# Another order of the preparation in a latent-attention kernel, with loads on semaphores of their own

### What is the reference?

```python
y = layernorm(x)                                   # x: 2 x 1024 x 128
nq, ckv = rms(y @ w_cq, g_q), rms(y @ w_ckv, g_kv) # 96 and 32 columns
k_rope = rope((y @ w_krope) / 16)                  # 64 columns, one for all 16 heads
q  = [nq @ w_dq_nope, rope(nq @ w_dq_rope)]
a1 = attn(q, [ckv @ w_dk_nope, k_rope], ckv @ w_dv, causal=True)
idx = sort(top_k(y @ w_imp, 32)); sel = y[idx]
a2 = attn(q, rope(sel @ w_selk), sel @ w_selv, causal=False)
a3 = attn(q, rope(y @ w_wink), y @ w_winv, causal=True)
g  = softmax(mean(y @ w_gate))
x  = x + (g[0] * a1 + g[1] * a2 + g[2] * a3) @ w_proj
x  = x + two_layers_of_local_attention_and_gelu(layernorm(x))
```

### What does the change do?

All of it lies in the preparation, but for the loads of `wselv` and `wselk`, which are issued at the start of the attention.

- Loads: the sync queue issues all four chunks of `x`; the scalar queue issues `ident`, `wlat` and the three weights to be turned. `wlat`, the three, `wwinv` and `wk` each have a semaphore of their own (the three share one).
- TensorE: the latents' products come ahead of the turning of the weights.
- VectorE: the statistics of chunks 2 and 3, and the normalisation of chunk 2, lie between the copies of the latents; the casts of the masks come after these; the last value copy goes to ScalarE.
- ScalarE: the squares come ahead of `wqnT`; `wkh` comes after `yTh` and the first value copy.
- GpSimd: its subtractions wait for `zk`.

```diff
--- before.py
+++ after.py
@@ -134,16 +134,15 @@
         block = ctx.enter_context(nc.Block())
         x_v = ins["x"].rearrange("(t p) c -> p t c", p=P)
         w_proj = ins["w_proj"]
-        small = [(wlat[:], ins["w_lat"]), (cosn[:], ins["cos_keys"]), (cols[:], ins["cols"]), (kx1[QK:, :], ins["key_rows"]),
-                 (causal[:], ins["causal"]), (wqn[:], ins["w_dq_nope"]), (wdk[:], ins["w_dk_nope"]), (wdv[:], ins["w_dv"])]
-        first = [(wwinv[:], ins["w_winv"]), (wk[:], ins["w_wink"].rearrange("c h d -> c (h d)"))]
+        turning = [(wqn[:], ins["w_dq_nope"]), (wdk[:], ins["w_dk_nope"]), (wdv[:], ins["w_dv"])]
+        small = [(cosn[:], ins["cos_keys"]), (cols[:], ins["cols"]), (kx1[QK:, :], ins["key_rows"]), (causal[:], ins["causal"])]
         weights = [
             (wq[:, :, 0:QK], ins["w_q"]), (K["cs"][0:ROPE], ins["cos_slots"]),
             (K["res"][:], ins["x_own"].rearrange("(t p) c -> p t c", p=P)),
             (late["wproj4"][:], w_proj.rearrange("(g p) c -> p g c", p=P)),
 
             (wp[32:64, :, :], w_proj.rearrange("(h d) c -> d h c", d=VD)), (wp[96:128, :, :], w_proj.rearrange("(h d) c -> d h c", d=VD)),
-            (late["iota"][:], ins["iota"]), (late["cs2"][:], ins["cos_ranks"]), (late["wselk"][:], ins["w_selk"]), (late["wselv"][:], ins["w_selv"]),
+            (late["iota"][:], ins["iota"]), (late["cs2"][:], ins["cos_ranks"]),
         ]
         SMALL, WEIGHTS = 16 * len(small), 16 * len(weights)
 
@@ -152,12 +151,12 @@
 
         @block.sync
         def _(sp):
-            for c in range(2):
+            for c in range(4):
                 sp.dma_start(x[:, chunk(c), :], x_v[:, chunk(c), :]).then_inc(S(f"x_loaded{c}"), 16)
             for dst, src in small:
                 sp.dma_start(dst, src).then_inc(S("small_loaded"), 16)
-            for dst, src in first:
-                sp.dma_start(dst, src).then_inc(S("first_loaded"), 16)
+            sp.dma_start(wwinv[:], ins["w_winv"]).then_inc(S("value_weights_loaded"), 16)
+            sp.dma_start(wk[:], ins["w_wink"].rearrange("c h d -> c (h d)")).then_inc(S("key_weights_loaded"), 16)
             for dst, src in weights:
                 sp.dma_start(dst, src).then_inc(S("weights_loaded"), 16)
             sp.wait_ge(S("weights_loaded"), WEIGHTS)
@@ -190,20 +189,26 @@
                 statistics(c)
             for c in range(2):
                 normalise(c)
-            for c in range(2, 4):
-                statistics(c)
+            statistics(2)
+
+            def latents_out(g):
+                dve.wait_ge(S("lat_full"), g + 1)
+                dve.tensor_copy(z[:, 2 * g:2 * g + 2, :], ps[:, 2 + g, :].rearrange("p (e n) -> p e n", e=2)[:, :, QL:QL + LAT]).then_inc(S("lat_copied"), 1)
+
+            latents_out(0)
+            statistics(3)
+            latents_out(1)
+            normalise(2)
+            for g in range(2, KT // 2):
+                latents_out(g)
+            for j in range(QT):
+                t = KT - QT + j
+                dve.tensor_copy(zq[:, j, :], ps[:, 2 + t // 2, BANK // 2 * (t % 2):BANK // 2 * (t % 2) + QL]).then_inc(S("latq_copied"), 1)
             dve.wait_ge(S("small_loaded"), SMALL)
             dve.tensor_scalar(gqs[:], cols[0:QL, 0:1], float(QK) ** -0.5, None, ALU.mult).then_inc(S("gqs"), 1)
             dve.tensor_copy(K["causalr"][:], causal[:]).then_inc(S("masks"), 1)
             dve.wait_ge(S("ident_loaded"), 16)
             dve.tensor_copy(K["identr"][:], ident[:]).then_inc(S("masks"), 1)
-
-            for g in range(KT // 2):
-                dve.wait_ge(S("lat_full"), g + 1)
-                dve.tensor_copy(z[:, 2 * g:2 * g + 2, :], ps[:, 2 + g, :].rearrange("p (e n) -> p e n", e=2)[:, :, QL:QL + LAT]).then_inc(S("lat_copied"), 1)
-            for j in range(QT):
-                t = KT - QT + j
-                dve.tensor_copy(zq[:, j, :], ps[:, 2 + t // 2, BANK // 2 * (t % 2):BANK // 2 * (t % 2) + QL]).then_inc(S("latq_copied"), 1)
 
             dve.wait_ge(S("squares"), 1)
             dve.tensor_reduce(ssq[:, 0:KT], sqk[:], AX.X, ALU.add).then_inc(S("ssq"), 1)
@@ -228,8 +233,6 @@
             dve.wait_ge(S("weightsT"), 1)
             dve.wait_ge(S("diag_zero"), 3)
             for n, dst in enumerate((wdk_diag, late["wdv_diag"])):
-                if n:
-                    normalise(2)
                 for r in range(4):
                     rows = slice(32 * r, 32 * r + 32)
                     dve.tensor_copy(dst[rows, :, rows], ps[rows, 6, P * n:P * (n + 1)].rearrange("p (g d) -> p g d", g=QUADS)).then_inc(S("diag"), 1)
@@ -239,8 +242,6 @@
                 keys = slice(BANK * c, BANK * (c + 1))
                 dve.wait_ge(S("kH1"), c + 1)
                 dve.tensor_tensor(K["kL1"][:, keys], kx1[0:QK, keys], K["kH1"][0:QK, keys].bitcast(F32), ALU.subtract).then_inc(S("kL1"), 1)
-            dve.wait_ge(S("v_full"), KT)
-            dve.tensor_copy(V[:, KT - 1, :], ps[:, 7, :]).then_inc(S("last_values"), 1)
 
         @block.gpsimd
         def _(pool):
@@ -254,6 +255,7 @@
             pool.affine_select(out=late["tri"][:], in_=late["tri"][:], pattern=[[1, P]], compare_op=ALU.is_ge, fill=0.0, base=0,
                                channel_multiplier=-1).then_inc(S("tri"), 1)
 
+            pool.wait_ge(S("zk"), 1)
             pool.wait_ge(S("wkh"), 1)
             pool.tensor_tensor(K["wkl"][:, 0:H * QK], wk[:], K["wkh"][:, 0:H * QK].bitcast(F32), ALU.subtract).then_inc(S("wkl"), 1)
             for c in range(2):
@@ -272,8 +274,9 @@
         @block.scalar
         def _(act):
             act.dma_start(ident[:], ins["ident"]).then_inc(S("ident_loaded"), 16)
-            for c in range(2, 4):
-                act.dma_start(x[:, chunk(c), :], x_v[:, chunk(c), :]).then_inc(S(f"x_loaded{c}"), 16)
+            act.dma_start(wlat[:], ins["w_lat"]).then_inc(S("latent_weights_loaded"), 16)
+            for dst, src in turning:
+                act.dma_start(dst, src).then_inc(S("turning_loaded"), 16)
             act.preload_act_table_set("natural_log_exp_and_others")
 
             def inverse_root(x, ln, done, name, nth):
@@ -297,20 +300,20 @@
                 act.activation(yT[:, BANK * g:BANK * (g + 1)], ps[:, g, :], ACT.Copy).then_inc(S("yT"), 1)
             for c in range(2, 4):
                 root_of_variance(c)
-            act.wait_ge(S("weightsT"), 1)
-            act.activation(wqnT[:].rearrange("p g l -> p (g l)"), ps[:, 7, 0:QUADS * QL], ACT.Copy).then_inc(S("wqnT"), 1)
-            act.wait_ge(S("first_loaded"), 16 * len(first))
-            act.activation(K["wkh"][:, 0:H * QK], wk[:], ACT.Copy).then_inc(S("wkh"), 1)
             act.wait_ge(S("lat_copied"), KT // 2)
             act.activation(sqk[:], z[:, :, 0:KVL], ACT.Square).then_inc(S("squares"), 1)
             act.wait_ge(S("latq_copied"), QT)
             act.activation(sqq[:], zq[:], ACT.Square).then_inc(S("squares"), 1)
-            values_out(0)
+            act.wait_ge(S("weightsT"), 1)
+            act.activation(wqnT[:].rearrange("p g l -> p (g l)"), ps[:, 7, 0:QUADS * QL], ACT.Copy).then_inc(S("wqnT"), 1)
             act.wait_ge(S("msq"), 2)
             inverse_root(msq[:], ln_msq[:], rrms[:], "rrms", 0)
             for c in range(2):
                 keys = slice(BANK * c, BANK * (c + 1))
                 act.activation(K["yTh"][:, keys], yT[:, keys], ACT.Copy).then_inc(S("yTh"), 1)
+            values_out(0)
+            act.wait_ge(S("key_weights_loaded"), 16)
+            act.activation(K["wkh"][:, 0:H * QK], wk[:], ACT.Copy).then_inc(S("wkh"), 1)
             for t in range(1, EARLY):
                 values_out(t)
             act.wait_ge(S("small_loaded"), SMALL)
@@ -326,7 +329,7 @@
 
             act.wait_ge(S("abs_full"), 1)
             act.activation(wq[:, :, QK:], ps[0:QL, 2, :].rearrange("l (h j) -> l h j", j=KVL), ACT.Copy).then_inc(S("wq"), 1)
-            for t in range(EARLY, KT - 1):
+            for t in range(EARLY, KT):
                 values_out(t)
 
         @block.tensor
@@ -339,14 +342,7 @@
                 if t % CH == CH - 1:
                     mm.then_inc(S("yT_full"), 1)
 
-            pe.wait_ge(S("small_loaded"), SMALL)
-            for n, w in enumerate((wdk, wdv)):
-                for g in range(QUADS):
-                    pe.transpose(ps[:, 6, P * n + KVL * g:P * n + KVL * (g + 1)], w[:, P * g:P * (g + 1)], ident[0:KVL, 0:KVL])
-            for g in range(QUADS):
-                mm = pe.transpose(ps[:, 7, QL * g:QL * (g + 1)], wqn[:, P * g:P * (g + 1)], ident[0:QL, 0:QL])
-            mm.then_inc(S("weightsT"), 1)
-
+            pe.wait_ge(S("latent_weights_loaded"), 16)
             for t in range(KT):
                 if t % CH == 0:
                     pe.wait_ge(S("yT"), t // CH + 1)
@@ -355,9 +351,17 @@
                 if t % 2:
                     mm.then_inc(S("lat_full"), 1)
 
+            pe.wait_ge(S("turning_loaded"), 16 * len(turning))
+            for n, w in enumerate((wdk, wdv)):
+                for g in range(QUADS):
```

(11 more changed lines are left out.)

### What does the profiler show before the change?

One profiled execution on the slowest core, in us unless ns is written; L12 is line 12 of the kernel. 1 busy time (PEld: TensorE's weight loads), 2 busy tenths in 40 slices (PEclk: granted clock), 3 DMA queues, 4 the chain that ended last, 5 costly groups with the idle time before them and its releaser, 6 DMA issues. The chain is left out here.

```text
span 497.1 us, 8398 instructions; the slowest of 8 cores (489.2 to 497.1 us)
## 1 busy us (share of the span) xinstructions
PE 447.6 (90%) x2818; PEld 327.4 (66%) x2818; DVE 356.7 (72%) x712; ACT 278.6 (56%) x580; POOL 298.5 (60%) x276
## 2 busy tenths in 40 slices
PE   1688989889999999999999999999988897888896
PEld 1456769666776767766776767766765654774486
DVE  6594885788778877778778778678512269949974
ACT  2365223554673664664755745646524357888964
POOL 1230113967888888887887888888868392004210
PEclk9979975999999999999999999999989899999998
DMA  7950000000000000051000000000000120001000
GB/s 189 190 118 3 1 2 0 2 0 2 1 0 2 1 1 23 1 171 59 5 6 0 7 5 2 7 6 0 7 6 1 55 46 8 1 2 31 23 1 16
DMA packets 14252, 12.46 MB, mean 25 GB/s; under 512 B 4758, under 2 KB 11936, under 8 KB 14148
## 3 DMA queue, kind: packets, MB, share of 16 engines
q1 hardware_dynamic: 13012, 11.35, 9.8%
q10 hardware_dynamic: 1200, 0.59, 0.5%
HBM read 10.38 MB, written 0.20 MB: 21 GB/s over the span
## 5 line engine op out<-in xcount | busy, mean ns | idle before, releaser
L846 POOL TENSOR_TENSOR psum<-psum,pr 128x712 f32<-128x712 f32 (+1 forms) x96 | 142.1, 1481 | 12.2 <-ACT pr L773 1.9
L880 DVE TENSOR_REDUCE mneg<-ps 128x1 f32<-128x768 f32 (+2 forms) x96 | 102.9, 1086 | 38.2 <-PE ps L601 38.1
L773 ACT ACTIVATE pr<-ps 128x712 f32<-128x712 f32 (+2 forms) x128 | 88.8, 694 | 66.2 <-PE ps L619 63.7
L827 POOL TENSOR_TENSOR kLw<-kx,kHw 96x1024 fp32r<-96x1024 f32 x16 | 38.5, 2409 | 30.7 <-ACT kHw L759 23.1
L617 PE MATMUL ps<-qL,kH 96*128 96x356 f32 (+1 forms) x128 | 49.1, 383 | 2.1 <-ACT mT L764 1.0
L635 PE MATMUL ps<-pr,cN 128*32 128x356 f32 (+2 forms) x256 | 48.7, 445 | 0.0
L635 PE MATMUL ps<-pr,V 128*32 128x356 f32 (+2 forms) x256 | 48.7, 445 | 0.0
L617 PEld LDWEIGHTS ps<-qL,kH 96*128 96x128 f32 x128 | 24.6, 193 | 31.8 <-issue 26.6
L619 PE MATMUL ps<-qH,kHw 98*128 98x356 f32 (+1 forms) x128 | 41.2, 322 | 0.0
L619 PE MATMUL ps<-qH,kH 98*128 98x356 f32 (+1 forms) x128 | 41.1, 321 | 0.0
L617 PE MATMUL ps<-qL,kHw 96*128 96x356 f32 (+1 forms) x128 | 41.0, 321 | 0.0
(11 more groups left out here) (292 smaller groups left out, 1155.4 us busy)
## 6 DMA issues: line engine op xcount, KB each, us to landing
wqkv<-in_w_qkv SPq DMA_DIRECT2D x1, 1536.0 KB
f_vO<-f_vN SPq DMA_DIRECT2D x10, 128.0 KB, 2.3
wk<-in_w_wink SPq DMA_DIRECT2D x1, 768.0 KB, 10.7
wselk<-in_w_selk SPq DMA_DIRECT2D x1, 768.0 KB, 6.1
w<-in_w SPq DMA_DIRECT2D x1, 682.0 KB
wq<-in_w_q SPq DMA_DIRECT2D x1, 576.0 KB, 12.7
x<-in_x SPq DMA_DIRECT2D x2, 256.0 KB, 4.8
x<-in_x ACTq DMA_DIRECT2D x2, 256.0 KB, 7.6
```

The lines of the kernel that those rows point to most:

```text
L773: act.activation(pr[(KT * u + i) % NPR][:, :, lo:], pair(k)[:, :, lo:NQ], ACT.Exp).then_inc(free[k], 1)
L827: pool.tensor_tensor(kLw[u % KEYS_AHEAD][:], kx[0:QK, :], kHw[u % KEYS_AHEAD][0:QK, :].bitcast(F32), ALU.subtract).then_inc(S("kLw_done"), 1)
L846: pool.tensor_tensor(psum[u % 2][:, :, lo:], psum[u % 2][:, :, lo:], tile[:, :, lo:], ALU.add).then_inc(S("summed"), 1)
L880: dve.tensor_reduce(mneg[:, QT * a + j:QT * a + j + 1], pair(k)[:, :, 0:w], AX.XY, ALU.max, negate=True).then_inc(free[k], 1)
```

### How long did it take before?

| | us |
|---|---|
| median of 3 runs | 496.74 (495.66 to 496.95) |
| the profiled execution's own time | 498.87 |
| its span, slowest core (core 6) | 497.1 |
| spans of the other seven cores | 489.2 to 493.5 |
| preparation, to the end of TensorE's last matmul there (core 6) | 37.7 |
| TensorE busy, core 6 | 447.6 (90%) |
| VectorE, ScalarE, GpSimd busy, core 6 | 356.7, 278.6, 298.5 |
| mean granted TensorE clock, core 6 and the others | 0.962 and 0.969 to 0.990 |

### What was expected?

Dependencies and the engines' own order, not throughput, were taken to set the preparation's end; 496.7 - 5.3 = 491.4, with 0.2 allowed for displaced work, gave 491.6 us, range 488.8 to 494.6.

### Did it help?

Change in run time: -0.93%.

| | before | after |
|---|---|---|
| median of all timed executions, us | 496.85 | 491.6 |
| undisturbed executions, us | 495.66 to 496.95, median 496.74 | 490.93 to 492.25, median 490.95 |
| ratio after to before | | 0.9907, 95% interval 0.9886 to 0.9928 |
| profiled execution: its own time | 498.87 | 490.93 |
| span of the slowest core | 497.1 (core 6) | 488.9 (core 2) |

One execution of each kernel in the medians was disturbed (537.06 and 526.57 us) and the ratios leave such ones out, but two profiles of experiments further down (subtractions early, last value copy) are of executions in which cores 4 and 5 had a low clock, so their single rows are shown of core 0. The change is worth about 4.6 us (0.93% of 496.85, with the interval 3.6 to 5.7); the two medians of three executions each lie 5.8 us apart.

A forecast was written before the change was run, and what follows sets the result against it.

The forecast's parts named there:

- The latents start 4.3 us earlier: TensorE in the preparation: with the latents' weights on their own semaphore and turning afterwards, latents start near 11.6, not 15.95.
- Beside GpSimd's subtractions VectorE loses about 4.3 us ahead of `zk`: VectorE in the preparation: one eight-column multiply loses 2.2 us and two rotation terms 1.07 each while GpSimd subtracts.
- The change holds the subtractions back until `zk` stands: GpSimd in the preparation: its subtractions come only after zk, forecast near 22 us, sparing VectorE about 4.3 us.
- The key transposes start 5.3 us earlier, near 26.2 instead of 31.49: TensorE in the preparation: the sixth value product ends near 26.2 us, and only then do the key transposes start.
- What follows keeps its 6.2 us, and the value copy moved to ScalarE hides under the fillers: Preparation's tail: 6.2 us kept, ending near 32.4; the moved copy's 0.6 us hides under the fillers' 2.41.
- The last normalisation may wait behind GpSimd, off TensorE's path: VectorE in the preparation: its last normalisation may wait behind GpSimd, off TensorE's path by some tenths.
- The selected weights land in about 7 us: Loads issued near 33 us: 1 MB, needed past 60, lands in about 7 us, ahead of the candidates' small transfer.
- The way to the other side, a longer low clock in the attention's ramp: Clock, 75 to 87 us: a longer dip costs the slowest core 6 us or more, time near 498; slower given 0.04.
- 0.2 allowed: Whole kernel: 0.2 us added for the displaced work, taking the sum from 491.4 to 491.6 us.

The follow-up runs named there:

- subtractions early: Changed kernel with GpSimd subtracting yT's two parts once ScalarE has rounded yT, then the keys' weights, with no wait for zk; 494.12 us, ratio to the kernel before 0.9942.
- last value copy: Kernel before with only the last value copy moved from VectorE to ScalarE; ratio to the kernel before 0.9992 [0.9958, 1.0026].

### Why the prediction came out as it did

The forecast was 491.6 us, 5.1 below the 496.7 that it started from. The measured median is 491.6, with three of four executions at 490.93 to 492.25, and the ratio of the times, 0.9907, puts the gain at 4.6 us (3.6 to 5.7). The total held; the steps behind it didn't all hold, and two misses of opposite sign stood in it.

The main cause. The attention starts 4.5 us earlier on the mean core (35.45 to 30.95 us) and the rest, 455.6 us against 456.3, keeps it. Three things add up to the 4.5. The key transposes on TensorE stand behind `zk` (the normalised and rotated latents of the keys, which VectorE makes) and behind the sixth value product. Before, VectorE's work on `zk`, slowed by GpSimd's subtractions, came last on six of the eight cores. With one wait added in the kernel before, which holds the subtractions back until `zk` is done, the transposes started at 26.69 us instead of 28.35, 1.7 earlier. From there on the value products are what they wait for. These start 1.6 us earlier in the changed kernel (17.8 instead of 19.4 us), since the latents start 3.8 us earlier (15.41 to 11.65: they no longer wait for the last of eight loads nor stand behind the turning), and the transposes start at 24.85, another 1.8 earlier. The last 1.0 us comes from behind the transposes.

None of these parts is worth its share alone. With the latents' earlier start taken out of the changed kernel (loads and TensorE's order as before) the attention started at 35.35 and the time was 0.9982 [0.9963, 1.0002] of that before: practically everything was gone, in part because TensorE's value products there wait for `wqnT` (the turned query weights), which ScalarE in its new order makes after the latents' squares. With the loads and TensorE's order alone changed in the kernel before the ratio was 1.0006 [0.9980, 1.0031]: nothing was won, since ScalarE had `wkh` (the rounded weights of the window keys) ahead of the squares and waited up to 4.14 us for its load, and GpSimd stood in the rotation again. With GpSimd's subtractions early again in the changed kernel the attention started 2.3 us later and the time was 0.9942 of that before. With only the subtractions held back in the kernel before, the time was 1.0053 [1.0034, 1.0073] of it: the conflict went into VectorE's last normalisations and held the end of the preparation.

Point by point:

- "The latents start 4.3 us earlier": 3.8 on the mean core, 15.41 to 11.65. It nearly held. What it brings is less: the value products start 1.6 us earlier, since they wait for `wqnT` behind the squares, a wait that the forecast didn't name.
- "Beside GpSimd's subtractions VectorE loses about 4.3 us ahead of `zk`": the mechanism held, the size was core 6's. A VectorE multiply that meets a subtraction ends with it: on core 0 the subtraction ran to 18.25 + 3.44 = 21.69 and the multiply to 20.91 + 0.81 = 21.72; on core 6 it met the subtraction earlier and took 2.38, on core 4 only 0.32. The mean over the cores is 1.1. So on the mean core the multiply lost 0.9 us, two rotation terms 1.07 each, and an add, which the forecast didn't count, 0.4 (0.86 instead of 0.43): 3.5 in all. With the subtractions held back in the kernel before `zk` came 3.4 us earlier. The Trainium skill, "SBUF — State Buffer", Who interferes with whom, states that the two engines lock a shared port pair for a whole instruction, and the one that comes second blocks; these end times agree.
- "The change holds the subtractions back until `zk` stands": they do come later, but the wait for `zk` doesn't do it. ScalarE's rounded weights `wkh`, for which the first subtraction also waits, are ready only after `zk` on every core (21.04 against 20.37 us on core 0), and their place on ScalarE is what holds GpSimd.
- "The key transposes start 5.3 us earlier, near 26.2 instead of 31.49": on core 6 they started at 24.52, 7.0 earlier, on the mean core at 24.85, 3.5 earlier. The 31.49 held a stretch at a granted clock of 0.50, from 26 to 31.5 us, that cores 0 to 5 didn't have and core 7 only in part (the transposes of these seven started at 27.1 to 28.7), and the forecast took it for the common case. This was the step that was mis-sized. That the value products and not `zk` would hold the transposes was right: `zk` was ready at 20.8 us on the mean core (22 was forecast), 4.0 ahead of them.
- "What follows keeps its 6.2 us, and the value copy moved to ScalarE hides under the fillers": this step was wrong. On seven of eight cores of the kernel before, VectorE's copy ended last, on six of them by some 0.8 us (34.07 against 33.30 on core 0), and there TensorE idled 1.1 us. From the transposes to the attention it is now 6.1 us instead of 7.3 there. With only the copy moved in the kernel before, it was 6.6 on core 0. On cores 0 to 5 TensorE had also waited 0.37 us for VectorE's `wdk_diag`, and no longer does. Together the tail gave 1.0 us of the mean start (7.1 us from the transposes to the attention before, 6.1 after), where the forecast had nothing. What the normalisation's move from the tail to the middle gave by itself wasn't measured.
- "The last normalisation may wait behind GpSimd, off TensorE's path": it took 4.24 us instead of 1.12 and cost nothing, since VectorE was through 1.1 us before TensorE. In the kernel before, with GpSimd waiting for `zk`, the same wait (4.93 us) ended the preparation and the time was 1.0053 [1.0034, 1.0073] of that before.
- "The selected weights land in about 7 us": 6.0 and 4.7 us on core 2, at most 6.2 and 4.9 on the others, ahead of the candidates' transfer at 40.19. It held. That they could set the end of the preparation if left there was not foreseen: with them put back among the preparation's loads the start was 0.9 us later and the ratio to the kernel before 0.9943 [0.9921, 0.9965]. TensorE's idle time ahead of the attention, longer on four cores, makes 0.6 of the 0.9; on two others `x` landed late in that run.
- The way to the other side, a longer low clock in the attention's ramp: it didn't come. On the mean of the eight cores the clock was 0.73 from 60 to 75 us and 0.80 from 75 to 90 us before, and 0.67 and 0.93 after: it fell a little sooner and recovered sooner, and what follows the start took 0.7 us less.

So on the mean core the parts were 3.5 us ahead of the transposes, 1.0 behind them and 0.7 behind the start of the attention, 5.2 in all, where the forecast had 5.3, nothing and nothing, less 0.2 allowed. Reading one core, and that one the exception (its start moved by 7.4 us, and the slowest core after the change was another one), gave the right sum partly by luck.

### What carries over to other kernels?

Where a stage ends at a meeting of all engines, find on each core which engine comes last, before pricing the chain of the busiest; the slowest core can be ruled by something the others don't have. An earlier input is worth nothing while a consumer has something slower ahead of it in its own list, here a wait of up to 4.14 us for a load ahead of squares of 0.4: move the orders together, and try each alone to see which are necessary. When a step waits for two things, here `zk` and the value products, an edit to one pays only until the other comes last. When two engines block each other, moving the conflict helps only if it lands in work that nothing waits for.

### What did the runs show of the hardware?

- A VectorE instruction caught by a GpSimd subtraction takes what is left of that one, as if it waited for its end. An eight-column multiply took 0.17 us free and 0.32 to 2.38 caught, and ended 0.02 to 0.03 us after the subtraction on all eight cores of the kernel before; four normalisations took 1.11 free and 4.24 to 4.93 caught. Four copies from PSUM into `wdv_diag` took 1.24 us both free and wholly beside `wkl`.
- Stretches of 3.14 to 3.25 us without matmuls, one on each core between the preparation and the attention of the kernel before with GpSimd's subtractions held back, went with a granted clock of 0.77 in the 15 us around them on two cores, 0.89 on five and 1.00 on one. With stretches of 0.30 to 1.12 us there, in the kernel before as it stands, it was 1.00 on seven cores. What followed took 2.5 us longer on the mean core, eight times the 0.3 us by which the start had moved; that the clock is the cause was not isolated.
- The load of `wk`, issued at 7.2 to 8.4 us over the cores in one execution of the changed kernel, landed 7.7 us later on core 3 and 12.2 us later on core 2. Whatever waits for it in an engine's list moves by that much from core to core.
